# Three edits to a one-core Perceiver block: two weight loads in an earlier chunk, residual copies and MLP sums placed elsewhere, chunk 1's first products before the scores of chunk 0

**Trace summary.** One profiled execution on the slowest core, in us unless ns is written; L12 is line 12 of the kernel. 1 busy time (PEld: TensorE's weight loads), 2 busy tenths in 40 slices (PEclk: granted clock), 3 DMA queues, 4 the chain that ended last, 5 costly groups with the idle time before them and its releaser, 6 DMA issues.

```text
span 1895.1 us, 50965 instructions
## 1 busy us (share of the span) xinstructions
PE 1883.6 (99%) x19413; PEld 1706.6 (90%) x19413; DVE 1211.2 (64%) x2138; ACT 1021.9 (54%) x1158; POOL 4.8 (0%) x18
## 2 busy tenths in 40 slices
PE   9999999999999999999999999999999999999999
PEld 8889999999898999999989899999998988978998
DVE  7676676667667667666766766766676675566322
ACT  6455455554544545555455454554555555556864
POOL 0000000000000000000000000000000000000000
PEclk9999999999999999999999999999999999999999
DMA  7566555555555655556565565555656555455784
GB/s 225 152 154 175 132 156 158 155 161 152 155 147 160 168 137 155 161 147 168 145 156 151 158 168 142 155 161 140 172 143 157 154 158 140 119 162 222 282 298 164
DMA packets 130875, 310.92 MB, mean 164 GB/s; under 512 B 33936, under 2 KB 37008, under 8 KB 112272
## 3 DMA queue, kind: packets, MB, share of 16 engines
q1 hardware_dynamic: 96160, 207.28, 41.3%
q10 hardware_dynamic: 34672, 103.04, 17.1%
HBM read 153.95 MB, written 0.52 MB: 82 GB/s over the span
## 4 chain that ended last, share of the span: by engine, by line
PE 97%; DMA 1%; SPq 1%; DVE 1%; ACT 0%; issue 0%; DVEq 0%
PE kp L890 24%; PE vp L915 24%; PE sc L931 19%; PE acc L951 18%; PE ps L1805 6%; PE ps L1790 1%; PE py L1818 1%; PE qk_p L1478 1%; PE vp L999 0%; DMA k_stack_r<-k_rows_hi 0%; DMA k_stack_r<-k_stack_r 0%; PE sc L1016 0%; DMA probs<-wkT_dram 0%; SPq L333 0%; SPq L342 0%; PE kp L979 0%
## 5 line engine op out<-in xcount | busy, mean ns | idle before, releaser
L429 ACT ACTIVATE probs<-sc 128x1024 f32<-128x1024 f32 x784 | 770.7, 1026 | 736.9 <-PE sc L931 583.3
L890 PE MATMUL kp<-x_combos,weights_r 128*128 128x256 f32 x4032 | 521.8, 278 | 0.0
L915 PE MATMUL vp<-more_weights,x_combos 128*128 128x256 f32 x4032 | 513.1, 276 | 0.0
L890 PEld LDWEIGHTS kp<-x_combos,weights_r 128*128 128x128 f32 x4032 | 486.7, 188 | 9.8 <-issue 9.5
L915 PEld LDWEIGHTS vp<-more_weights,x_combos 128*128 128x128 f32 x4032 | 483.0, 188 | 0.6 <-issue 0.4
L931 PE MATMUL sc<-rows_r,k_stack_r 96*128 96x256 f32 x3136 | 436.4, 280 | 3.5 <-DMA k_stack_r<-k_stack_r 3.3
L931 PEld LDWEIGHTS sc<-rows_r,k_stack_r 96*128 96x128 f32 x3136 | 393.0, 188 | 25.3 <-issue 24.1
L951 PE MATMUL acc<-probs,v 128*32 128x256 f32 x6272 | 354.4, 380 | 0.0
L675 DVE TENSOR_TENSOR parts<-parts,kp 128x512 f32<-128x512 f32 x240 | 164.4, 685 | 278.2 <-PE kp L890 278.2
L951 PEld LDWEIGHTS acc<-probs,v 128*32 128x32 f32 x6272 | 195.9, 110 | 131.4
L612 DVE TENSOR_TENSOR x_combos<-ctx_raw,x_combos 128x512 fp32r<-128x512 f32 x240 | 166.1, 692 | 8.2
(11 more groups left out here) (217 smaller groups left out, 885.8 us busy)
## 6 DMA issues: line engine op xcount, KB each, us to landing
k_stack_r<-k_rows_hi SPq DMA_DIRECT2D x784, 64.0 KB, 2.3
k_stack_r<-k_stack_r SPq DMA_DIRECT2D x196, 256.0 KB, 3.0
k_stack_r<-k_rows_lo SPq DMA_DIRECT2D x780, 64.0 KB, 2.5
ctx_raw<-ctxT_dram ACTq DMA_DIRECT2D x48, 1024.0 KB, 6.3
weights<-w_all_dram ACTq DMA_DIRECT2D x176, 256.0 KB, 3.6
w_raw<-w_all_dram SPq DMA_DIRECT2D x44, 1024.0 KB, 4.9
weights<-wqk_dram ACTq DMA_DIRECT2D x2, 1024.0 KB, 11.7
probs<-wvT_dram SPq DMA_DIRECT2D x2, 512.0 KB, 8.0
```

The costliest lines, as they stand in the source:

```text
L429: nc.scalar.activation(probs[:, place(par, n), :], sc[g % 2][:], ACT.Sigmoid).then_inc(probs_ready, 1)
L890: last = nc.tensor.matmul(k2[:, r, :], wk[i - 1][:, k, a, r * P:(r + 1) * P], xc[:, i - 1, k, b, :], start=i in FRESH and r == 0 and n == ...
L915: last = nc.tensor.matmul(v2[:, r, :], xc[:, i - 1, k, b, r * P:(r + 1) * P], wv_c[i - 1][:, k, a, :], start=i in FRESH and r == 0 and n == 0,
```

**Timings so far.**

| what | value |
|---|---|
| median of 3 runs | 1896.12 us (1893.43 to 1899.2) |
| profiled execution, its own time | 1896.81 us |
| its span | 1895.1 us |
| PE busy | 1883.6 us (99%) |
| PE weight loads busy | 1706.6 us (90%) |
| DVE busy | 1211.2 us (64%) |
| ACT busy | 1021.9 us (54%) |
| DMA, mean | 164 GB/s |
| chain that ended last | PE 97%, DMA 1%, SP queue 1%, DVE 1% |

**Task.**

```python
x = x + _L0_xattn_ref(_layernorm(x), ctx, ctx, Wq, Wk, Wv, Wo)      # x 1x256x512, ctx 1x25088x512
x = x + _L0_attn_ref(_layernorm(x), Wqk, bqk, Wv, bv, Wn, bn, Wo, bo)
x = x + _L0_ffn_ref(_layernorm(x), w1_w, w1_s, w2_w, w2_s, h1_w, h1_s, h2_w, h2_s, w3_w, w3_s)

# cross attention, 16 heads of 32
q = (query @ Wq.T).reshape(B, L, H, D) * D ** (-0.5)
k = (key @ Wk.T).reshape(B, -1, H, D)
v = (value @ Wv.T).reshape(B, -1, H, D)
scores = sigmoid(einsum('blhd,bshd->bhls', q, k))
o = einsum('bhls,bshd->blhd', scores, v).reshape(B, L, E)
return o @ Wo.T
# self attention: q @ k masked and divided by exp(n), no softmax; the MLP (hidden 2048) has ternary weights
```

**Modification.** Eight places are edited. In the last chunk but one ScalarE now issues the load of `wv` behind sigmoid 5 and that of `wq` behind sigmoid 9; the last chunk issues only `wk` (behind sigmoid 3) and `wo`. VectorE's roundings of `wv` stand one step earlier among the sums of the values, and `last` weighs three units, then four at a time, between its score pairs. In chunk 0 the products of chunk 1 start before the first pair of scores, with the copies of `kp` and `vp` ahead of the sigmoids, and the wait for the stacked queries stands behind the first products. One copy at the start (`v0_part(0)`) stands before two other ScalarE instructions. Behind self attention the copies of the residual `x2` move behind the roundings on ScalarE, or to VectorE; the MLP's four banks are taken in another order, and its first tile begins with two of four slices of `x`.

```diff
@@ -378,6 +378,8 @@
                 if k_next and split_next:
+                    if first:
+                        sp.wait_ge(scores_ready, 4)
                     for q in range(4):
@@ -491,9 +493,9 @@
             x0_round(3)
+            v0_part(0)
             x0_round(4)
             k0_part(1)
-            v0_part(0)
             for a in range(LT):
@@ -528,11 +530,8 @@
                                             f32(kr_lo[D * j:D * (j + 1), 1, :, :])).then_inc(lo_moved[3], 16)
-                    nc.scalar.dma_start(next_weights[:, 0], wv).then_inc(keep["wv_loaded"], 16)
                 elif n == 3:
                     seed(kp, 0, k_sum)
-                    nc.scalar.dma_start(next_weights[:, 1], wqk[:, :, 0:E]).then_inc(keep["wq_loaded"], 16)
-                elif n == 5:
                     nc.scalar.dma_start(next_weights[:, 2], wqk[:, :, E:2 * E]).then_inc(keep["wk_loaded"], 16)
@@ -548,10 +547,23 @@
                 keys_ahead = k_next and not split_next
-                saved = (0, 3) if par == 0 and not first else (1, 3)
+                saved = (0, 3) if par == 0 else (1, 3)
+                if first:
+                    act.wait_ge(q_moved, MOVED)
+                    act.wait_ge(q_stacked, 2 * MOVED)
+                    k_part(m)
+                    v_part(m)
                 for n, at in enumerate(BY_HALF):
                     sigmoid(c, par, n, at, first)
-                    if k_next and n == saved[0]:
+                    if first and n == 1:
+                        k_first(m)
+                        v_first(m, 1 - par)
+                    elif first and n == 3:
+                        act.wait_ge(x_ready, c * 7 + 7)
+                        nc.scalar.dma_start(raw[:], ctxT[c + 2]).then_inc(ctx_loaded, 16)
+                    elif first:
+                        pass
+                    elif k_next and n == saved[0]:
                         k_part(m)
@@ -564,9 +576,15 @@
                             nc.scalar.dma_start(raw[:], ctxT[c + 2]).then_inc(ctx_loaded, 16)
+                    if keys_ahead and n == 5:
+                        act.wait_ge(k_made, (m - 1) * 7 + 2)
+                        nc.scalar.dma_start(next_weights[:, 0], wv).then_inc(keep["wv_loaded"], 16)
                     if keys_ahead and n == 7:
...
                         nc.scalar.dma_start(raw[:], woT).then_inc(wo_loaded, 16)
+                    if keys_ahead and n == 9:
+                        act.wait_ge(k_made, (m - 1) * 7 + 4)
+                        nc.scalar.dma_start(next_weights[:, 1], wqk[:, :, 0:E]).then_inc(keep["wq_loaded"], 16)
                     if keys_ahead and n == 15:
@@ -751,9 +769,9 @@
                     x_combo(m, i, first)
-                    if i == 5 and not split_next:
+                    if i == 5 and not split_next or i == 6 and first:
                         k_first_rest(m)
-                if split_next:
+                if split_next and not first:
                     k_first_rest(m)
@@ -778,13 +796,13 @@
                     v_summed(m, 1 - par, 4)
-                    v_summed(m, 1 - par, 5)
                     dve.wait_ge(keep["wv_loaded"], 16)
                     later_round(keep["wv"][0], next_weights[:, 0], 2)
+                    v_summed(m, 1 - par, 5)
+                    later_rest(keep["wv"], next_weights[:, 0], slice(0, 2), wv_split)
                     v_summed(m, 1 - par, 6)
-                    later_rest(keep["wv"], next_weights[:, 0], slice(0, 2), wv_split)
+                    later_rest(keep["wv"], next_weights[:, 0], slice(2, KE), wv_split)
                     v_summed(m, 1 - par, 7)
-                    later_rest(keep["wv"], next_weights[:, 0], slice(2, KE), wv_split)
 
@@ -1021,8 +1039,6 @@
                 pe.wait_ge(ready, 8)
-            pe.wait_ge(q_moved, MOVED)
-            pe.wait_ge(q_stacked, 2 * MOVED)
 
@@ -1075,27 +1091,29 @@
                 def last():
-                    weigh(c, par, range(2), order)
+                    weigh(c, par, range(3), order)
                     pair(5)
-                    weigh(c, par, range(2, 6), order)
+                    weigh(c, par, range(3, 7), order)
                     pair(6)
-                    weigh(c, par, range(6, 10), order)
+                    weigh(c, par, range(7, 11), order)
                     pair(7)
-                    weigh(c, par, range(10, N), order)
+                    weigh(c, par, range(11, N), order)
 
                 def alone():
-                    pair(0)
                     keys(1)
                     values(1)
-                    pair(1)
+                    pe.wait_ge(q_moved, MOVED)
+                    pe.wait_ge(q_stacked, 2 * MOVED)
+                    pair(0)
                     keys(2)
                     values(2)
-                    pair(2)
+                    pair(1)
                     keys(3)
                     values(3)
-                    pair(3)
+                    pair(2)
                     keys(4)
                     values(4)
+                    pair(3)
                     weigh(c, par, range(8), order, first)
@@ -1358,9 +1376,6 @@
             root(nc, act, keep, mv, var_ready, sd_ready, 0, 0)
-            nc.scalar.activation(x2[:, 0, :], out_p[0], ACT.Copy).then_inc(keep["x2_saved"], 1)
-            act.wait_ge(chain, 2)
-            nc.scalar.activation(x2[:, 1, HALVES[0]], out_p[1], ACT.Copy).then_inc(keep["x2_saved"], 1)
             act.wait_ge(shift_ready, 1)
@@ -1368,6 +1383,7 @@
                 nc.scalar.activation(x_part(x_hi, n), xT_p[n], ACT.Copy).then_inc(x_rounded, 1)
+            nc.scalar.activation(x2[:, 0, :], out_p[0], ACT.Copy).then_inc(keep["x2_saved"], 1)
             table(nc, keep, ACT.Silu)
@@ -1450,12 +1466,12 @@
                                     ALU.mult, ALU.mult).then_inc(shift_ready, 1)
+            nc.vector.tensor_copy(x2[:, 1, HALVES[0]], out_p[1]).then_inc(x2_ready, 1)
             summed(2)
...
             norm.inverse(1)
-            dve.wait_ge(keep["x2_saved"], 2)
-            dve.wait_ge(x2_ready, 1)
+            dve.wait_ge(x2_ready, 2)
             for at in HALVES:
@@ -1626,6 +1642,7 @@
         ps = [stack.enter_context(nc.psum_tensor(f"ps{i}", [P, 2, L], F32)) for i in range(4)]
+        ps = ps[2:] + ps[:2]
         py = [stack.enter_context(nc.psum_tensor(f"py{i}", [P, E], F32)) for i in range(LT)]
@@ -1729,6 +1746,7 @@
                 units(dve, one)
+                dve.wait_ge(keep["x2_saved"], 1)
                 for a in range(LT):
@@ -1754,18 +1772,17 @@
 
-                    pe.wait_ge(keep["x_rounded"], 3)
                     for t, (wt, x) in enumerate(terms(hi, lo, keep["x_hi"], keep["x_lo"])):
-                        if t == passes - 1:
-                            pe.wait_ge(keep["x_split"], 3)
-                        for w in range(2):
-                            for k in (0, 2, 1, 3):
-                                halves = t == passes - 1 and w == 1 and k == 3
-                                for at in (slice(0, P), slice(P, L)) if halves else (slice(0, L),):
-                                    last = nc.tensor.matmul(ps[0][:, w, at], wt[:, w, 0, k, :], x[:, k, at],
-                                                            start=t + w + k == 0,
-                                                            stop=t == passes - 1 and k == 3 and at.stop == L,
-                                                            skip_group_check=True)
+                        for ks, parts in (((0, 1), 2), ((2, 3), 3)):
+                            pe.wait_ge(keep["x_split"] if t == passes - 1 else keep["x_rounded"], parts)
+                            for w in range(2):
+                                for k in ks:
+                                    halves = t == passes - 1 and w == 1 and k == 3
+                                    for at in (slice(0, P), slice(P, L)) if halves else (slice(0, L),):
+                                        last = nc.tensor.matmul(ps[0][:, w, at], wt[:, w, 0, k, :], x[:, k, at],
+                                                                start=t + w + k == 0,
+                                                                stop=t == passes - 1 and k == 3 and at.stop == L,
+                                                                skip_group_check=True)
                     last.then_inc(sums_ready, 1)
@@ -1781,6 +1798,8 @@
                                 continue
+                            if n == 2:
+                                pe.wait_ge(keep["x2_saved"], 1)
                             if n >= 4:
```

**After the run.** About level: a run takes 0.17% less time than it did.

| | before | after |
|---|---|---|
| median | 1897.02 us (15 runs, 1893.43 to 1901.25) | 1893.11 us (15 runs, 1891.92 to 1897.26) |
| profiled execution, its own time | 1896.81 us | 1891.92 us |
| its span | 1895.1 us | 1890.2 us |
| PE busy | 1883.6 us | 1882.7 us |
| idle of PE (span less busy) | 11.5 us | 7.5 us |

The ratio is 0.9983, 95% interval 0.9976 to 0.9989. Of 1897.02 us that is 3.2 us faster (2.1 to 4.6). The medians lie 3.9 us apart and the two profiled executions 4.9 us. The profiled execution of after is the fastest of its 15 runs, so its trace is read for where time went and not for how much the median moved.

What follows compares the result with a forecast made beforehand. The prediction took TensorE to bound the kernel, busy for 1883.6 of 1895.1 us at full clock. Its terms summed to 3.3 + 0.4 + 0.3 + 0.2 = 4.2 us won, for 1892.0 us, with a range of 1888.8 to 1896.5.

Steps and rivals of the forecast that it cites:

- Only TensorE's idle time can be won: Whole kernel: TensorE is busy 1883.6 of 1895.1 us, so a reordering can win only what it idles.
- 3.3 us, the stack of the last key quadrant lands in time: Last chunk's scores: with two weight loads a chunk earlier the stack lands some 5 us or more sooner, covering 3.3 us.
- 0.4 us, three units weighed before the next scores: Last chunk: weighing three units instead of two before the next score pair saves about 0.4 us more.
- 0.3 us, the copy of the first values earlier: Opening: v0_part(0) moved earlier gives back the 0.3 us that TensorE waits there.
- The products of chunk 1 ahead of the scores win nothing: Chunk 0: starting these products before the scores wins nothing, since no wait stands there in the profile of before.
- 0.2 us before the MLP: MLP's first tile: it begins a slice early, which wins 0.2 of the 0.6 us wait.
- the cost that the prediction named: Before the MLP: VectorE takes a copy on the path to the second layernorm half; 0.2 of 0.6 us counted.
- The way to a slower time, moved loads on the stacks of the last chunk but one: Stacks there land 4 us late, holding TensorE up, and the tail loses 1 us: nothing won, about 1897 us.
- Full clock: Whole kernel: TensorE was taken to be busy for 1883.6 of 1895.1 us at full clock.

**Why the prediction was right in its main step, and where it missed.**

The changed kernel took 1893.11 us in the median against 1897.02 us before, ratio 0.9983 (0.9976 to 0.9989), so 3.2 us faster. The prediction was 1892.0 us, a sum of 4.2 us off 1896.12 us, with a chance of 0.73 for a change within 0.3%, which is what was measured. The main cause is the two weight loads of 1,024 KB taken out of the last chunk. With the loads moved alone the kernel took 1893.38 us against 1897.08 us (ratio 0.9984, 0.9975 to 0.9993). With all of the change but the loads it took 1895.90 us (ratio 0.9998, 0.9989 to 1.0007).

- **Only TensorE's idle time can be won.** Right for 4.0 of the 4.9 us between the two traces: PE's idle went from 11.5 to 7.5 us. The other 0.9 us came off its busy time, 1883.6 to 1882.7 us. A short stall can be counted as busy: the score pair behind the first weighing of the last chunk, eight products in both, took 1.58 us with the old grouping and 1.19 us with the new.
- **3.3 us, the stack of the last key quadrant lands in time.** Right in mechanism, and in size in the trace. The last of the high parts of the keys landed after 7.75 us beside the three weight loads, and their second copy after 7.57 us beside `wk`, `wo` and the rest of `wq`. In the changed kernel they needed 5.2 us beside `wk` and 2.9 us beside no weight load, so the stack was complete about 7 us sooner, and the waits of 3.3 us were gone. That it is traffic was shown from both sides. Moving `wv` alone brought the two moves to 5.5 and 4.1 us, and moving `wq` alone to 6.6 and 6.0 us, with waits of 0 and 0.6 us left for this quadrant. The Trainium skill ("DMA: Bandwidth & Descriptors", section "Issuing engines are not separate DMA queues") says that DMAs from any engine end up on the same 16 DMA engines and interleave. The traces agree: the loads are ScalarE's and the delayed moves SyncE's.
- **0.4 us, three units weighed before the next scores.** Right. With the old grouping the part from the first weighing of the last chunk to the output projection took 11.21 us, with the new one 10.82 us.
- **0.3 us, the copy of the first values earlier.** Too small for the step itself. With that edit alone and the first weights taken up at the same 8.58 us, the query projection began 0.53 us earlier. Only 0.13 us of it was left at the first weighing (52.15 against 52.28 us).
- **"The products of chunk 1 ahead of the scores win nothing".** This step failed. It was read from one trace, in which no wait stood there. The part from the value blocks to the first weighing took 14.61 us in that trace, but 15.01 us with the opening alone changed and 15.03 us with `wv` alone moved and the opening as before. With the products ahead it took 14.71 us. So in these single traces the edit costs 0.10 us where nothing is late and saves 0.30 us where something is. That it is the faster opening which makes the inputs late is not shown: with `wq` alone moved the value blocks ended as early and the part took 14.62 us. The edits of the opening together gained 52.28 - 51.85 = 0.43 us with the first weights taken up at the same time.
- **0.2 us before the MLP.** Half of it came, and the cost that the prediction named is where the rest went. The first tile began 0.10 us earlier relative to the output projection. It now waits for the second of ScalarE's three copies of `x` instead of the third. But measured from the first transpose this copy began 0.16 us later (1725.41 - 1723.86 us against 1730.10 - 1728.71 us), and VectorE's second layernorm half, which had taken over the copy of `x2`, 0.25 us later (1724.47 - 1723.86 us against 1729.07 - 1728.71 us).
- **The way to a slower time, moved loads on the stacks of the last chunk but one.** The sum gave it no share, and it does occur in part. With both loads moved and nothing else, TensorE waited 1.53 us for the third quadrant. With the whole change but the old grouping it waited 1.19 us. The profiled execution of the changed kernel had no such wait, and it is the fastest of 15. With the loads alone four of 11 runs, the traced one among them, took 1894.85 to 1895.49 us and seven 1892.76 to 1893.62 us. If this wait is what parts the two groups, it is in fewer than half of the runs and does not set the median; only one of these runs was traced, so that stays open, and with it why the medians moved 3.9 us and the two traces 4.9 us.
- **Full clock.** The sum has no term for TensorE's clock, and the timed runs speak for one. Of the 36 runs of the kernel before that were timed beside the experiments, 15 had a mean granted clock of 1.000 and took 1893.38 to 1895.97 us; the other 21 had 0.999 or 0.998, and all took longer, 1896.65 to 1899.75 us. With all of the change but the loads, six of 11 runs were below 1.000 and took 1895.90 to 1898.71 us. In the three kernels with one or both loads moved that were timed 11 to 15 times, nine of 37 were below 1.000, and only one of the nine took more than 1893.53 us (1897.26 us); a mean below 1.000 can also come from behind the last products, where the clock was 0.52 between 1890 and 1892 us in the trace of after. At a mean of 1.000 alone the medians are 1895.04 us before and 1892.61 us after, 2.4 us apart instead of 3.9, though these runs were not timed side by side. So a part of the gain is probably a fall of the clock behind the long wait that no longer happens. One run with such a fall was traced (below), so where it lay in the others is not shown. The profiled execution of the kernel before fits neither group: it took 1896.81 us at a clock of 1.000, with the whole wait of 3.07 us.

The sum of the terms as the traces give them is 3.95 us in the last chunk, 0.43 us in the opening (with the first weights taken up at the same time) and 0.10 us before the MLP, 4.5 us in all. Forecast were 3.7, 0.3 and 0.2 us. That 1892.0 us came close to the measured 1893.11 us is in part luck, as a term too small in the opening, one too large before the MLP and two left out stand in one sum.

**What to carry to other kernels.**

Where one wait of the bounding engine ends on a small DMA, compare that DMA's landing time with its own median over the kernel. A landing of 7.6 us where 3.0 is usual is a reason to look for bulk traffic beside it; here moving one of three large loads away took most of the wait. Look also at what the load lands beside in its new place, since the delay can move to the step before. A wait that one trace does not show can stand in the next: here one of 0.4 us came and went between traces of the same opening. And one trace per kernel can be untypical, so set its time among those of the timed runs before a term is read from it.

**What the runs showed of the hardware.**

One wait of TensorE cost more than itself. In the run with only the opening changed TensorE was idle for 3.03 us on the last stack, and behind it the granted clock was 0.50 (the 1.2 GHz level) between 1681 and 1683 us. The 32 weighing matmuls took 3.09 us in its chain, where those of the kernel before took 1.86 us after an idle time of 3.07 us with the clock at 1.00. From the delayed score pair to the output projection it was 1688.33 - 1679.90 = 8.43 us against 1687.30 - 1680.48 = 6.82 us, so 1.6 us more behind nearly the same wait. The Trainium skill ("TensorE: Matmul & The Clock Gate", section "What's actually happening") names 1.2 GHz as the state after idle time and says that the hardware's window runs freely, so that the moment of the change varies; two like waits with unlike outcomes agree with that. Of the 36 timed runs of the kernel before, 21 had a mean granted clock below 1.000, and they were the 21 slowest (1896.65 us and more, against 1895.97 us and less).

A move of 64 KB, 2.3 us in the median of the kernel before, took 7.1 us in the median beside loads of 1,024 KB that ScalarE had issued, and one of 256 KB took 8.0 us instead of 3.0.
